# Transposed queries stored by the chunk products and loaded into the sweep's stationary tiles; output reports one step later

## The chip, the core and the metric

The kernel runs on one core of a Trainium2 chip. The core has five engines with queues of their own: PE (matrix products), DVE and ACT (vector and scalar work), POOL (vector work and its own transfers) and SP, which here does nothing but wait and issue transfers. Sixteen DMA engines move the data for all queues. The metric is the device time of one execution in microseconds; the median of several executions is compared.

## The reference

The whole program is a graph network, a feed-forward mixture, a second graph network, and a gated linear attention with expert routing. Only the last part matters here. Each of four experts runs, over the tokens that chose it, a recurrence on a 64 x 64 state per head:

```python
def step(S, x):
    qt, kt, vt, bt, gt = x
    S = S * jnp.exp(gt)[..., None, None]
    kv = jnp.einsum('bhk,ebhkv->ebhv', kt, S)
    delta = (vt[None] - kv) * bt[..., None]
    S = S + kt[None, :, :, :, None] * delta[..., None, :]
    ot = jnp.einsum('bhk,ebhkv->ebhv', qt * scale, S)
    return (S, ot)
```

Keys `kt` and queries `qt` are normalised projections of the token, `gt` a decay, `bt` a step size. There are 10000 tokens, 8 heads, and each token goes to two experts.

## The kernel before

All arithmetic is in float32. The projections write one row per token and expert choice to the table `rows`: 512 columns of keys, 512 of queries, 8 of decays, then 512 of values. Rows of one expert lie behind each other, padded, in 160 chunks of 128 rows. Two stages work on the chunks.

**The products** (`chunk_products`, line 1678) treat chunks independently, in a ring of four buffers. Per chunk SP loads keys, queries and decays into `f_comp` (line 1723). PE transposes the keys and then the queries into the two tiles `f_turned` (line 1828), ACT copies each into `f_bq` (line 1873), and PE multiplies keys with keys and keys with queries, by half chunks of 64 (line 1835). POOL spreads the decays (line 1789), PE sums them (`f_dsum`, line 1853), ACT takes the exponential, DVE applies it to the products (lines 1918 to 1925), and SP stores the results as `bk` and `aq` (lines 1727, 1728). SP then waits until the stores of two chunks earlier have landed and reports their buffers free (`out_free`, line 1733). Beside this POOL inverts the triangular 32 x 32 blocks of the first group of 32 chunks (lines 1949, 1951).

**The sweep** (`recur`, line 1983) walks over the chunks in order and carries the state `c_S`. Nearly all tiles exist twice, index `u` for even and odd chunks. Step n on PE: `read(0)` multiplies the stationary tile `c_wq` with the state for the first half of chunk n-1; the products of `c_X` with the inverse `c_td` for chunk n (line 2239); `write(0)`; a transpose of the next inverse (`turn`); four transposes of the queries of chunk n from `c_comp` (line 2249); `read(1)`; `below`; four transposes of solved keys (line 2262); `write(1)`; `close`; the outputs (line 2273). In `c_wq` slots 1 and 2 hold transposed queries (copied by ACT, line 2316), slots 0 and 3 the negated solved keys (line 2323). DVE takes what was read (`take`), adds the output of an older chunk into `c_O`, and advances the state in four pieces behind each `write` (`advance`, line 2357); at the end it scales the keys into `c_kd` (line 2374). POOL scales the keys into `c_X` (`prepare`, line 2139) and inverts the blocks of the group after next.

SP carries all loads of the sweep in one queue, in program order; each `hold` is a wait for an engine. One step is: inverse `c_tt`, four `c_ad`, values into `c_X`, the chunk's row `c_comp`, two stores of `c_O` to `orows`, then a wait until these two have landed, and the load `c_qk` of the chunk of the next step:

```python
if d:
    hold(sp, K, oready, n + 1)
    for s in range(2):
        sp.dma_start(orows[...], O[u][halfs[1 - s]]).then_inc(o_out[u], 16)
if d and b:
    sp.wait_ge(o_out[u], i * 32)
    sp.nop().then_inc(o_free, 1)
if m and b:
    hold(sp, K, ofull, n)
    load_q(n + 1, 1 - u)
```

At the end of each group of 32 chunks SP also loads the blocks of a later group, 1 MB in each of four steps, and POOL stores the inverses.

Of the kernel before, what the change touches and what calls it, by code (L numbers as in the profile page):

```python
# [11 lines left out]
D = 512  # L12
# [11 lines left out]
H = 8  # L24
DK = 64
CH = 128
# [1651 lines left out]
def chunk_products(nc, K, rows, g, gall, keep, bk, aq, inv):  # L1678
# [8 lines left out]
    with ExitStack() as ctx:  # L1687
        P = Pools(nc, ctx, "f")
        comp = [P.sb(f"comp{j}", [128, CKQ]) for j in range(JB)]
        bq = [P.sb(f"bq{u}", [128, 4, 2, 128]) for u in range(2)]  # L1690
# [28 lines left out]
        with nc.Block() as block:  # L1719
            @block.sync  # L1720
            def _(sp):
# [97 lines left out]
            def _(pe):  # L1819
                pe.wait_ge(made, 1)  # L1820

                def step(i, j, a, b):
                    c, u = i * JB + j, j % 2
# [7 lines left out]
                    def product(p):  # L1831
                        for s in range(2):
                            for hh in range(2):
                                h = halfs[hh]
                                m = pe.matmul(kq[1 - u][hh][halfs[s], p], bq[1 - u][h, p, 0, halfs[s]],
                                              bq[1 - u][h, p, :, halfs[s]], start=True, stop=True)
# [28 lines left out]
            def _(act):  # L1865
                def step(i, j):
# [3 lines left out]
                    act.wait_ge(kfull, c + 1)  # L1870
                    for n in range(2):
                        act.wait_ge(tfull, c * 2 + n + 1)
                        act.activation(bq[u][:, :, n, :], turned[n][:].rearrange("p (a b) -> p a b", a=4), ACT.Copy).then_inc(tfree, 1)
# [18 lines left out]
            def _(dve):  # L1892
                for s, n in ((tfree, 2), (kfree, 2), (kfull, 2), (dfull, JB), (dec_ready, 2), (out_free, JB), (dec_free, JB)):
# [19 lines left out]
                def step(i, j, b):  # L1913
                    c, u = i * JB + j, j % 2
                    if b:
# [5 lines left out]
                        dve.wait_ge(kfull, c + 2)  # L1921
# [61 lines left out]
def recur(nc, K, rows, g, bk, aq, inv, orows):  # L1983
# [8 lines left out]
    with ExitStack() as ctx:  # L1992
        P = Pools(nc, ctx, "c")
        two = lambda name, shape: [P.sb(f"{name}{u}", shape) for u in range(2)]
        comp = two("comp", [128, CKQ])
# [18 lines left out]
        c_in, q_in, t_in, x_in, d_in = P.sems("c_in"), P.sems("q_in"), P.sems("t_in"), P.sems("x_in"), P.sems("d_in")  # L2014
        (zeroed, turned, turned_ready, crossfull, cross_ready, lowfull, td_ready, pool_ready, kd_ready, afull, uwready, qfull, qready, wfull, wready,
         usfull, uready, sfull, sready, oqready, ofull, oready, o_free) = (P.sem(n) for n in (
            "zeroed", "turned", "turned_ready", "crossfull", "cross_ready", "lowfull", "td_ready", "pool_ready", "kd_ready", "afull", "uwready", "qfull",
            "qready", "wfull", "wready", "usfull", "uready", "sfull", "sready", "oqready", "ofull", "oready", "o_free"))
# [25 lines left out]
        with nc.Block() as block:  # L2044
            @block.sync
            def _(sp):
# [17 lines left out]
                def step(i, u, m, b, d, more):  # L2064
                    n = i * 2 + u
                    if more:
# [5 lines left out]
                        hold(sp, K, afull, n * 2 + 2)  # L2072
# [20 lines left out]
                for u in range(2):  # L2093
                    load_d(u, u)
                    load_x(u, u)
                    load_q(u, u)
                sp.dma_start(orows[NP:NP + 128, :], K.zero[:, 0:D]).then_inc(dumped, 16)
                step(0, 0, True, False, False, True)
                step(0, 1, True, True, False, True)
                for n in range(NGR):  # L2100
                    lo = 1 if n == 0 else 0
# [26 lines left out]
            def _(pool):  # L2128
# [5 lines left out]
                def prepare(i, u):  # L2134
# [3 lines left out]
                    hold(pool, K, qfull, k + 1)  # L2138
# [528 lines left out]
```

## Time and profile before

| | us |
|---|---|
| three runs | 6977.80, 6984.58, 6997.93 |
| median | 6984.58 |
| the profiled execution | 6996.85 |
| its span in the trace | 6995.2 |
| products, 160 chunks | 3847 to 4503 |
| sweep, 160 chunks | 4503 to 6365 |

Over the span PE is busy 6099.6 us (87%), DVE 3840.7 (55%), POOL 2373.7 (34%), ACT 2148.7 (31%). Such shares are means over stages with different limits; the trace is read stage by stage. Releasers of a wait are inferred, and an engine that waits is only of interest where somebody waits for it in turn. SP has no busy time in the profile; what shows it at work are the times at which it issues, and its own list of waits.

### The profile page before, as it was taken

What the parts mean: (1) busy time and instruction counts of PE and PEld (TensorE: products, weight loads), DVE (VectorE), ACT (ScalarE), POOL (GpSimd) and SP (SyncE); (2) the same over time, 40 slices, a digit from 0 to 9 for tenths busy, and PEclk for the clock granted to TensorE, in tenths of its full rate; (3) what the DMA queues carried; (4) which work ended last, traced back from release to release, by engine and by line L of the source; (5) the groups of instructions that cost most, each with busy time, mean ns of one, the idle gap of its engine ahead of it and who ended that gap; (6) DMA issues with size and microseconds to landing.
All of it is one profiled execution on the core that took longest, in us unless ns stands there. A gap on an engine that the chain in (4) does not pass through costs nothing. (4 is left out here: it accounts for less than half of the span.)

```text
span 6995.2 us, 147292 instructions
## 1 busy us (share of the span) xinstructions
PE 6099.6 (87%) x47474; PEld 3595.3 (51%) x47474; DVE 3840.7 (55%) x9991; ACT 2148.7 (31%) x4278; POOL 2373.7 (34%) x1494
## 2 busy tenths in 40 slices
PE   4998999999865999899998788788888888887999
PEld 1443444444322444434443555577778777775444
DVE  3775444554343455476666577454545454555555
ACT  1332111111111222211111555454545454552222
POOL 2552000000086000022222388474747556103431
PEclk8999999999987999999999899898988899998999
DMA  8876444443178677445554888746464555545664
GB/s 218 175 172 158 131 119 124 124 119 107 53 152 162 170 190 192 144 167 173 177 176 158 294 283 281 215 131 170 132 173 133 158 147 142 148 133 159 187 176 130
DMA packets 841839, 1145.67 MB, mean 164 GB/s; under 512 B 439761, under 2 KB 496121, under 8 KB 839114
## 3 DMA queue, kind: packets, MB, share of 16 engines
q1 hardware_dynamic: 617498, 803.25, 40.7%
q0 software_dynamic: 220576, 318.70, 17.4%
q10 hardware_dynamic: 3600, 22.06, 1.1%
q14 instruction: 128, 1.05, 0.1%
q8 instruction: 37, 0.61, 0.0%
HBM read 635.73 MB, written 507.21 MB: 163 GB/s over the span
## 5 line engine op out<-in xcount | busy, mean ns | idle before, releaser
L1568 PE MATMUL e_proj<-e_w,e_feat 128*125 128x512 f32 x1920 | 830.5, 596 | 32.9 <-DMA e_feat<-h3T 17.0
L1568 PEld LDWEIGHTS e_proj<-e_w,e_feat 128*125 128x125 f32 x1920 | 362.4, 189 | 499.8 <-issue 482.8
L2239 PE MATMUL c_banks<-c_X,c_td 128*128 128x128 f32 x2560 | 416.0, 330 | 129.7 <-POOLq L2140 128.7
L2357 DVE SCALAR_TENSOR_TENSOR c_S<-c_S,kg_total,c_sg 128x64 f32<-128x64 f32 x1280 | 273.9, 276 | 462.5 <-PE c_sg L2227 462.5
L1951 POOL TENSOR_TENSOR kg_inverse<-kg_inverse,kg_tmp 128x480 f32<-128x480 f32 (+31 forms) x186 | 489.9, 2634 | 28.3 <-issue 2.9
L1949 POOL TENSOR_TENSOR kg_tmp<-kg_blocks,kg_inverse 128x480 f32<-128x480 f32 (+31 forms) x186 | 442.6, 2380 | 52.8 <-issue 28.2
L2239 PEld LDWEIGHTS c_banks<-c_X,c_td 128*128 128x128 f32 x2560 | 382.3, 237 | 148.5 <-issue 142.6
L2139 POOL TENSOR_TENSOR c_X<-c_comp,kg_gamma 128x512 f32<-128x512 f32 x160 | 169.5, 1059 | 822.2 <-DMA c_comp<-rows 795.1
L2349 DVE TENSOR_TENSOR c_U<-c_uw,c_us 64x512 f32<-64x512 f32 x320 | 219.2, 685 | 384.8 <-PE c_us L2216 384.6
L1605 POOL DMA_INDIRECT rows<-e_row,e_ix x160 | 225.4, 1408 | 602.1 <-issue 337.4
L2216 PE MATMUL c_us<-c_S,c_wq 64*128 64x64 f32 x5120 | 388.0, 294 | 10.7 <-issue 9.8
L2310 ACT ACTIVATE c_uw<-c_banks 128x512 f32<-128x512 f32 x320 | 191.1, 597 | 646.8 <-PE c_banks L2239 646.8
L823 POOL DMA_DIRECT2D table<-k_zero x42 | 31.6, 757 | 1022.7 <-PE b_turned L834 1018.2
L2216 PEld LDWEIGHTS c_us<-c_S,c_wq 64*128 64x128 f32 x5120 | 344.1, 201 | 53.1 <-issue 45.1
L849 PE MATMUL b_acc<-bw_wdown,b_hid 128*125 128x512 f32 x800 | 356.9, 593 | 0.0
L872 PE MATMUL b_up<-b_featC,bw_wup 128*128 128x500 f32 x800 | 347.0, 586 | 0.0
L390 PE MATMUL a_acc<-a_w,a_feat 128*125 128x512 f32 x640 | 290.0, 609 | 55.9 <-DVE a_xin L337 55.9
L593 PE MATMUL n_total<-n_gath,n_eq 125*125 125x512 f32 x400 | 214.2, 700 | 124.9 <-DVEq L557 91.2
L2491 PE MATMUL g_pg<-g_wg,g_feat 128*125 128x512 f32 x640 | 291.5, 599 | 35.3 <-DMA g_feat<-h3T 22.1
L855 PE MATMUL b_acc<-bw_w,b_featB 128*125 128x512 f32 x640 | 297.8, 610 | 21.3 <-DVE b_x L999 20.6
L1593 ACT ACTIVATE e_row<-e_proj 125x512 f32<-125x512 f32 x240 | 126.0, 598 | 619.1 <-PE e_proj L1568 564.1
L1217 PE MATMUL d_acc<-dw_w,d_hid 128*125 128x512 f32 x640 | 291.6, 599 | 0.8 <-ACT d_hid L1274 0.8
(374 smaller groups left out, 11536.8 us busy)
## 6 DMA issues: line engine op xcount, KB each, us to landing
f_comp<-rows SPq DMA_DIRECT2D x160, 516.0 KB
c_comp<-rows SPq DMA_DIRECT2D x160, 516.0 KB
table<-k_zero POOLq DMA_DIRECT2D x42, 1024.0 KB, 6.7
bk<-f_pk SPq DMA_DIRECT2D x160, 256.0 KB
aq<-f_pq SPq DMA_DIRECT2D x160, 256.0 KB
c_X<-rows SPq DMA_DIRECT2D x160, 256.0 KB
c_qk<-aq SPq DMA_DIRECT2D x160, 256.0 KB
orows<-c_O SPq DMA_DIRECT2D x320, 128.0 KB, 3.7
```

What stands on the lines that cost most here:

```text
L390: m = pe.matmul(acc[g % 2][0:R, :], feat[:, k, g * R:(g + 1) * R], w1[:, k, :], start=(k == 0), stop=(k == KC - 1))
L849: pe.matmul(acc[g % 2][0:R, :], hid[:, h, g * R:(g + 1) * R], wdown[:, h, :], start=(h == 0), stop=False)
L855: m = pe.matmul(acc[g % 2][0:R, :], featB[:, k, g * R:(g + 1) * R], w2[:, k, :], start=(k == 0), stop=(k == KC - 1))
L872: m = pe.matmul(up[h % 2][:, 0:GR], wup[:, k, h * 128:(h + 1) * 128], featC[:, k, :], start=(k == 0), stop=(k == KC - 1))
L1217: m = pe.matmul(acc[g % 2][0:R, :], hid[:, k, g * R:(g + 1) * R], w2[:, k, :], start=(k == 0), stop=(k == KC - 1))
L1568: m = pe.matmul(proj[g % 2][j][:], feat[u][:, k, g * R:(g + 1) * R], wt[:, j, k, :], start=(k == 0), stop=(k == KC - 1))
L1949: eng.tensor_tensor(t, B[:, 0:m, h0:h1, m:m + 1].to_broadcast(shape), r[:, m:m + 1, h0:h1, m:32].to_broadcast(shape), ALU.mult)
L1951: eng.tensor_tensor(r[:, 0:m, h0:h1, m:32], r[:, 0:m, h0:h1, m:32], t, ALU.subtract)
L2216: mm = pe.matmul(us[:, v, p * DK:(p + 1) * DK], wq[w][halfs[v], p, 2 * s:2 * s + 2, :].rearrange("p a i -> p (a i)"), S[s][halfs[v], p], s ...
L2239: mm = pe.matmul(yb[j][:, h, :], td[u][:, 4 * j + h, :], X[u][:, 4 * j + h, :], start=True, stop=True)
L2357: dve.scalar_tensor_tensor(S[1 - s][:, p, :], S[s][:, p, :], g.total[:, bass.ds(r * 8 + s * 4 + p, 1)], sg[:, s, p, :], ALU.mult, ALU.add) ...
L2491: mm = pe.matmul(pg[g % 2][:], feat[u][:, k, g * R:(g + 1) * R], wg[:, k, :], start=(k == 0), stop=(k == KC - 1))
```

## The change

The products keep both transposed tiles of a chunk in one tile `kq_T` of a ring of four (before: `bq`, two of them), and SP stores its query half as the new table `qt`. ACT therefore waits until the buffer of four chunks earlier has been stored (`out_free`), ahead of its copies. In the sweep a new load `load_w` brings a chunk's transposed queries from `qt` directly into slots 1 and 2 of `c_wq`; PE's `read(0)` waits for it. The four query transposes, ACT's copy of them and the semaphores `qfull` and `qready` go; where they were waited for, `afull` and `wready` stand. The chunk's row `c_comp` is loaded with the 512 key columns only. SP's wait for the output stores now concerns the stores of the step before, and stands ahead of this step's stores. DVE scales the keys (`c_kd`) ahead of `advance(1)` instead of behind it.

```diff
 def chunk_products(...):
-        bq = [P.sb(f"bq{u}", [128, 4, 2, 128]) for u in range(2)]
+        kq_T = [P.sb(f"kqT{j}", [128, 2, 4, 128]) for j in range(JB)]
...
                 def leave(c, j):
+                    sp.wait_ge(tfree, c * 2 + 2 + 2)
+                    sp.dma_start(qt[bass.ds(c, 1), :, :].rearrange("a p n -> p (a n)"), kq_T[j][:, 1].rearrange("p q i -> p (q i)")).then_inc(p_out[j], 16)
                     sp.wait_ge(p_ready, c + 1)
...
-                    sp.wait_ge(p_out[j], (i + 1) * 32)
+                    sp.wait_ge(p_out[j], (i + 1) * 48)
...
                     act.wait_ge(kfull, c + 1)
+                    act.wait_ge(out_free, c + 1)
                     for n in range(2):
                         act.wait_ge(tfull, c * 2 + n + 1)
-                        act.activation(bq[u][:, :, n, :], ...
+                        act.activation(kq_T[j][:, n], ...
...
 def recur(...):
-        comp = two("comp", [128, CKQ])
+        comp = two("comp", [128, D])
...
-                    sp.dma_start(comp[u][:], rows[bass.ds(c * CH, CH), 0:CKQ]).then_inc(c_in[u], 16)
+                    sp.dma_start(comp[u][:], rows[bass.ds(c * CH, CH), 0:D]).then_inc(c_in[u], 16)
+
+                def load_w(c, u):
+                    sp.dma_start(wq[u][:, :, 1:3, :].rearrange("p q s i -> p q (s i)"), line(qt[bass.ds(c, 1), :, :]).rearrange("p (q i) -> p q i", q=4)).then_inc(w_in[u], 16)
...
                         hold(sp, K, pool_ready, n + 1)
-                        hold(sp, K, qfull, n + 3)
                         hold(sp, K, kd_ready, n + 1)
                         load(n + 2, u)
+                    if d and b and left:
+
+                        sp.wait_ge(o_out[1 - u], (i if u else i - 1) * 32)
+                        sp.nop().then_inc(o_free, 1)
                     if d:
                         hold(sp, K, oready, n + 1)
...
-                    if d and b:
-                        sp.wait_ge(o_out[u], i * 32)
-                        sp.nop().then_inc(o_free, 1)
                     if m and b:
                         hold(sp, K, ofull, n)
                         load_q(n + 1, 1 - u)
+                        load_w(n + 1, 1 - u)
...
                         if s == 0:
                             pe.wait_ge(wready, r + 2)
+                            pe.wait_ge(w_in[w], (i + u) * 16)
...
-                    if m:
-                        pe.wait_ge(wready, n + 1)
-                        for p in range(4):
-                            mm = pe.transpose(qw[:, p, :], comp[u][:, D + p * 128:D + (p + 1) * 128], K.ident[:])
-                        mm.then_inc(qfull, 1)
                     if b:
                         read(1)
...
-                    if m:
-                        act.wait_ge(qfull, n + 1 + 2)
-                        act.activation(wq[u][:, :, 1:3, :], qw[:].rearrange("p q (s i) -> p q s i", s=2), ACT.Copy).then_inc(qready, 1)
...
                         take(1)
-                        advance(1)
                     if m:
...
                         dve.tensor_tensor(kd[u][:], heads(comp[u][:, 0:D]), wide(g.rest[:, bass.ds(n, 1), :]), ALU.mult).then_inc(kd_ready, 1)
+                    if b:
+                        advance(1)
```

SP's queue in one step of the sweep, here a step at a group's end where it is written out (the loop has the same transfers in the same order). Before:

```order
L2054 DMA c_tt<-inv 128x256
L2062 DMA c_ad<-bk 128x1x32 x4
L2057 DMA c_X<-rows 128x8x64
L2051 DMA c_comp<-rows 128x1032
L2081 DMA orows<-c_O 64x512 x2
L2048 DMA c_qk<-aq 128x512
```

After:

```order
L2057 DMA c_tt<-inv 128x256
L2068 DMA c_ad<-bk 128x1x32 x4
L2063 DMA c_X<-rows 128x8x64
L2054 DMA c_comp<-rows 128x512
L2090 DMA orows<-c_O 64x512 x2
L2051 DMA c_qk<-aq 128x512
L2060 DMA c_wq<-qt 128x4x128
```

The chunk's row is half as wide and a seventh kind of transfer stands behind `c_qk`; the wait for the stores, which is no row of its own, stood behind them and stands ahead of them now.

PE in one step of the sweep, between the first and the second write of the state (`c_us` is what `read` fills, `c_sg` what `write` fills). Before:

```order
L2227 MATMUL c_sg<-c_U,c_kd 64x64 x8
L2177 MATMUL c_banks<-k_ident,c_tt 128x128 x2
L2249 MATMUL c_qw<-k_ident,c_comp 128x128 x4
L2216 MATMUL c_us<-c_S,c_wq 128x64 x8
L2188 MATMUL c_banks<-c_turned_t,c_ad 32x32 x16
L2262 MATMUL c_qw<-k_ident,c_uw 128x128 x4
```

After:

```order
L2238 MATMUL c_sg<-c_U,c_kd 64x64 x8
L2187 MATMUL c_banks<-k_ident,c_tt 128x128 x2
L2227 MATMUL c_us<-c_S,c_wq 128x64 x8
L2198 MATMUL c_banks<-c_turned_t,c_ad 32x32 x16
L2268 MATMUL c_qw<-k_ident,c_uw 128x128 x4
```

Between `turn` and `read(1)` the four transposes of the queries are gone; the rest keeps its order.

## Rows read from the trace of the kernel before

**Rows 1.** Windows by stage; columns: stretch, length, busy by engine (count), clock, DMA.
```profile
core 0: us, PE busy (x) PEld busy (x) DVE busy (x) ACT busy (x) POOL busy (x), PEclk, DMA share, GB/s
3847.00:4503.00 656.00, 514.85 (x6752) 354.30 (x6752) 415.49 (x815) 328.74 (x703) 409.05 (x305) 0.93 0.88 277
4503.00:6365.00 1862.00, 1594.30 (x29758) 1423.61 (x29758) 957.12 (x2240) 930.43 (x2080) 944.84 (x456) 0.88 0.54 146
```

**Rows 2.** Windows in the products: first all engines, then DVE's line 1918, one per chunk.
```profile
3880.00:3980.00 100.00, 100.00 (x1422) 69.95 (x1420) 76.50 (x166) 66.32 (x143) 34.12 (x32) 1.00 1.02 349
...
3880.00:3980.00 100.00, 29.62 (x34) 1.00 1.02 349
4020.00:4360.00 340.00, 121.86 (x91) 0.98 0.88 280
4420.00:4460.00 40.00, 10.16 (x13) 0.97 0.93 313
```

**Rows 3.** SP's own waits in the sweep: waiter, releaser, us in total, times, longest.
```profile
SPq L2084 <- DMA orows<-c_O: 548.4, 159, 5.4
```

**Rows 4.** Timeline of SP, one step of the sweep: start, length of issue.
```profile
6022.09 0.34 SPq L2048 DMA_DIRECT2D c_qk<-aq  x1
...
6023.29 2.92 SPq L2062 DMA_DIRECT2D c_ad<-bk  x4
...
6028.08 1.31 SPq L2081 DMA_DIRECT2D orows<-c_O  x2
6033.04 0.34 SPq L2048 DMA_DIRECT2D c_qk<-aq  x1
```

**Rows 5.** Windows in the sweep, DVE's line 2374 alone (one per step), clock, DMA.
```profile
6019.60:6305.30 285.70, 18.14 (x25) 0.92 0.49 133
5983.00:6019.60 36.60, 4.15 (x4) 1.00 0.58 163
6305.30:6341.20 35.90, 3.22 (x4) 1.00 0.59 168
4798.40:4876.50 78.10, 4.58 (x5) 0.74 0.79 208
5174.10:5248.40 74.30, 3.95 (x5) 0.70 0.80 216
5550.40:5629.10 78.70, 4.62 (x5) 0.72 0.79 210
5930.50:5973.50 43.00, 3.44 (x3) 0.76 0.78 208
```

**Rows 6.** Waits of the engines in the sweep.
```profile
PE c_banks L2239 <- POOLq L2140: 128.7, 100, 5.4
```

**Rows 7.** Timeline in the sweep: a chunk's load is issued, POOL's work on it starts.
```profile
5708.79 0.34 SPq L2051 DMA_DIRECT2D c_comp<-rows  x1
...
5713.84 1.04 POOL L2139 TENSOR_TENSOR c_X<-c_comp,kg_gamma 128x512 f32<-128x512 f32 x1 [2.77 <-DMA c_comp<-rows]
```

**Rows 8.** The page's transfers: issues, KB each, median us to landing where given.
```profile
f_comp<-rows SPq DMA_DIRECT2D x160, 516.0 KB
...
bk<-f_pk SPq DMA_DIRECT2D x160, 256.0 KB
...
orows<-c_O SPq DMA_DIRECT2D x320, 128.0 KB, 3.7
```

**Rows 9.** Timeline of a quick step: DVE's advance, PE's query transposes and read(1).
```profile
6005.77 0.85 DVE L2357 SCALAR_TENSOR_TENSOR c_S<-c_S,kg_total,c_sg 128x64 f32<-128x64 f32 x4 [0.58 <-PE c_sg L2227]
6005.82 0.60 PE L2249 MATMUL c_qw<-k_ident,c_comp 128*128 128x128 f32 x4
...
6006.36 0.44 PE L2216 MATMUL c_us<-c_S,c_wq 64*128 64x64 f32 x4
```

**Rows 10.** Timeline of POOL: the largest elimination in a group.
```profile
5405.40 3.88 POOL L1949 TENSOR_TENSOR kg_tmp<-kg_blocks,kg_inverse 128x2048 f32<-128x2048 f32 x1 [0.47 <-issue]
5409.42 4.56 POOL L1951 TENSOR_TENSOR kg_inverse<-kg_inverse,kg_tmp 128x2048 f32<-128x2048 f32 x1
```

**Rows 11.** SP's waits in the products, 3900 to 4440 us.
```profile
SPq L1733 <- DMA aq<-f_pq: 0.5, 2, 0.3
```

More of the change, by code:

```diff
@@ L1677, with chunk_products @@
 halfs = [slice(0, SUB), slice(SUB, 128)]
-def chunk_products(nc, K, rows, g, gall, keep, bk, aq, inv):
+def chunk_products(nc, K, rows, g, gall, keep, bk, aq, qt, inv):
     JB = 4
@@ L1834, in product @@
                                 h = halfs[hh]
-                                m = pe.matmul(kq[1 - u][hh][halfs[s], p], bq[1 - u][h, p, 0, halfs[s]],
-                                              bq[1 - u][h, p, :, halfs[s]], start=True, stop=True)
+                                m = pe.matmul(kq[1 - u][hh][halfs[s], p], kq_T[v][h, 0, p, halfs[s]],
+                                              kq_T[v][h, :, p, halfs[s]], start=True, stop=True)
                         return m
@@ L1870, in step @@
                     act.wait_ge(kfull, c + 1)
+                    act.wait_ge(out_free, c + 1)
                     for n in range(2):
                         act.wait_ge(tfull, c * 2 + n + 1)
-                        act.activation(bq[u][:, :, n, :], turned[n][:].rearrange("p (a b) -> p a b", a=4), ACT.Copy).then_inc(tfree, 1)
+                        act.activation(kq_T[j][:, n], turned[n][:].rearrange("p (a b) -> p a b", a=4), ACT.Copy).then_inc(tfree, 1)
                     act.wait_ge(dec_free, c + 1)
@@ L1892, in _ @@
             def _(dve):
-                for s, n in ((tfree, 2), (kfree, 2), (kfull, 2), (dfull, JB), (dec_ready, 2), (out_free, JB), (dec_free, JB)):
+                for s, n in ((tfree, 2), (kfree, 2), (kfull, JB), (dfull, JB), (dec_ready, 2), (out_free, JB), (dec_free, JB)):
                     dve.drain().then_inc(s, n)
@@ L1980, in shares, with recur @@
     return out
-def recur(nc, K, rows, g, bk, aq, inv, orows):
+def recur(nc, K, rows, g, bk, aq, qt, inv, orows):
     with ExitStack() as ctx:
@@ L2062, in load_d, with step @@
                             sp.dma_start(ad[u][:, s, b, :], bk[bass.ds(c, 1), first[s], 32 * H + 128 * b:32 * H + 128 * b + 128].rearrange("a p (e i) -> (a e) p i", e=4)).then_inc(d_in[u], 16)
-                def step(i, u, m, b, d, more):
+                def step(i, u, m, b, d, more, left=True):
                     n = i * 2 + u
@@ L2071, in step @@
                         load_d(n + 2, u)
-                        hold(sp, K, afull, n * 2 + 2)
+                        hold(sp, K, afull, n * 2 + 2 + 3)
                         load_x(n + 2, u)
                         hold(sp, K, pool_ready, n + 1)
-                        hold(sp, K, qfull, n + 3)
                         hold(sp, K, kd_ready, n + 1)
                         load(n + 2, u)
+                    if d and b and left:
+                        sp.wait_ge(o_out[1 - u], (i if u else i - 1) * 32)
+                        sp.nop().then_inc(o_free, 1)
                     if d:
@@ L2099, in _ @@
                 step(0, 1, True, True, False, True)
+                step(1, 0, True, True, True, True, False)
+                step(1, 1, True, True, True, True)
                 for n in range(NGR):
-                    lo = 1 if n == 0 else 0
+                    lo = 2 if n == 0 else 0
                     with sp.Fori(0, GB - 3 - lo) as i:
@@ L2137, in prepare @@
                     hold(pool, K, c_in[u], (i + 1) * 16)
-                    hold(pool, K, qfull, k + 1)
+                    hold(pool, K, afull, k * 2 + 1)
                     pool.tensor_tensor(X[u][:, :, DK:2 * DK], heads(comp[u][:, 0:D]), wide(g.gamma[:, bass.ds(k, 1), :]), ALU.mult)
@@ L2337, in _ @@
                 dve.wait_ge(zeroed, 1)
-                for sem, n in ((qfull, 2), (sfull, 9), (uready, 3), (oready, 2), (uwready, 2), (wready, 1), (oqready, 1), (sready, 4),
+                for sem, n in ((afull, 3), (sfull, 9), (uready, 3), (oready, 2), (uwready, 2), (wready, 1), (oqready, 1), (sready, 4),
                                (o_free, 2), (b_ready, 1)):
@@ L2632, in program @@
                 gall = Pools(nc, until_gates, "ka").sb("gall", [128, NCH, H])
-                chunk_products(nc, K, rows, g, gall, keep, bk, aq, inv)
-            recur(nc, K, rows, g, bk, aq, inv, orows)
+                chunk_products(nc, K, rows, g, gall, keep, bk, aq, qt, inv)
+            recur(nc, K, rows, g, bk, aq, qt, inv, orows)
         finish(nc, K, h3T, x3, orows, a, weights, pos, out)
```

19 lines of the change are left out of this document (10 added, 9 removed).

## The prediction

> **What bounds the kernel now.** The profiled execution took 6996.85 us (span 6995.2). I read first the busy time by stage: the change touches only the products, 3847 to 4503 us, and the sweep, 4503 to 6365 us [rows 1]. All other stages are left out of the sum, since nothing in them moves.
>
> In the products the transfers are dense: DMA share 0.88 over the whole stage, and 1.02 at 349 GB/s in the 100 us from 3880 [rows 1, 2]. In those 100 us 34 chunks pass, 2.94 us each, and in the 40 us from 4420 another 13 at 3.08 us; PE is busy for all of the first 100 us. In the 340 us from 4020, POOL has its block inversion beside the gates, and 91 chunks take 3.74 us each at share 0.88 [rows 2]. So two engines' work and the DMA engines stand close together, and room in the DMA engines is the scarcest.
>
> In the sweep PE is busy 1594 of 1862 us, which invites the reading that PE is the bound. The queue's own waits say otherwise. SP waits 548.4 us in 159 steps for the output rows it has just stored to land (line 2084), 3.45 us a step, and hardly for anything else [rows 3]. One step of that queue, from one load of `qk` to the next, is 6022.09 to 6033.04: 10.95 us, of which about 3.5 are that wait and 7.5 are issuing, 2.92 of them the four small `ad` loads [rows 4]. SP is never idle by anyone else's doing, so it sets the pace: 25 steps in 285.7 us, 11.43 us each [rows 5]. What it delivers late is then waited for: PE stands 128.7 us for POOL's scaled keys [rows 6], and POOL makes these as soon as the chunk's keys have landed [rows 7]. The counter-proof is in the steps where SP is ahead, behind a group boundary: 4 steps in 36.6 us and 4 in 35.9, 9.06 us each, at a granted clock of 1.00 against 0.92 in the SP-bound stretch [rows 5]. I take that as the pace of the arithmetic.
>
> **The change, part by part.** The sum is made against the profiled time.
>
> *Output report one step later (sweep, SP).* The wait moves from the stores just issued to those of the step before. Landing takes 3.7 us from issue [rows 8], and the report now comes some 8 us after issue, so the wait should be empty. SP's step falls from 10.95 to about 7.5 us. DVE may write an output tile only after that report; it is given about 8 us into a step and needed in the next step's first third, so nothing new waits while SP keeps up.
>
> *New load `c_wq<-qt` (sweep, SP).* One more issue a step, between 0.34 us (`qk`, the same bytes in whole rows) and 0.73 (a quarter of the `ad` group) [rows 4]. I take 0.5, as it is one issue of the first kind with more pieces. SP then needs 8.0 us a step, under PE's 9.06. The narrower chunk load (512 instead of 1032 columns) gives back the bytes that `wq` takes, so the traffic of a step stays the same; at the quicker pace the share rises from 0.49 to about 0.6, as in the fast stretches [rows 5]. The new load is issued at the end of PE's step n and is needed at the head of step n+2, one PE step later, 8.9 us less some 1 us in which SP issues `qk` first. The nearest landing on record is that of a 516 KB chunk: issued at 5708.79, used by POOL at 5713.84, 5.05 us [rows 7]. So it should be there with 2 to 3 us to spare.
>
> *Query transposes and their copy (sweep, PE and ACT).* Four transposes, 0.60 us a step on PE, and one ACT copy of about the same length. They stood where PE must wait anyway: write(0) is followed by DVE's advance of the state, starting 6005.77 and four pieces long (0.85 us); read(1) may start on the first piece, at 6005.77 + 0.21 + about 0.15 for the handover, and it started at 6006.36 [rows 9]. So not 0.60 but about 0.2 us is won; bounds 0 and 0.60. ACT's copy is off the path. The pace becomes 9.06 - 0.2, about 8.9.
>
> *Keys scaled for the write (`kd`) ahead of advance(1) on DVE.* 0.8 us (3.22 for 4) [rows 5] ahead of the state's second advance. PE is then in `close` and the output products, and read(0) comes only after those; cover is about 1 us, so nothing. If the cover is gone it costs up to 0.8 us a step, 114 us over 142 steps. The gain, an earlier chunk load, is counted in the pace.
>
> *POOL.* Its longest elimination step is 1.04 + 3.88 + 4.56 us plus about 0.5 in gaps, 10.0 us [rows 7, 10], above 8.9. Some nine of 32 chunks come near it. Were each late by 0.7 us, four groups would pay 25 us; POOL now gets its keys up to 4 us earlier and can run ahead, so I take 8; bounds 0 and 40.
>
> *Sum for the sweep.* Eighteen steps at the four group boundaries take 78.1, 74.3, 78.7 and 43.0 us, 274 in all, at DMA share 0.79 [rows 5]; there the big block transfers bound, and I give back only 10 of the 62 us that SP waits in them. Eight steps are already fast. The other 134 hold the rest, 1862 - 274 - 72 = 1516 us; of that about 30 us (an estimate, filling and draining at three steps' worth) stays. So after: 134 x 8.9 + 30 + 8 x 8.9 + 264 + 8 = 1566 us, a gain of **296 us**.
>
> *Store of the transposed queries (products).* 160 stores of 256 KB, same form as `bk`. A chunk's traffic goes from 516 + 256 + 256 KB = 1.053 MB to 1.315 MB [rows 8]. At the 349 GB/s of the densest stretch that is 3.77 us a chunk. The 47 chunks of the dense stretches go from 2.98 to 3.77: +37 us. The 91 chunks beside POOL: by rate 3.77 (+0.03), by share 3.74 x 0.88 x 1.25 = 4.11 (+0.37); I take +0.25, as alternating load on POOL leaves gaps: +23. The other 22, about +0.7 each: +15. Together **+75 us**; bounds 0 (all of it hidden) and 0.25 x 0.88 x 656 = 144.
>
> The Trainium skill (DMA: Bandwidth & Descriptors, Specifications) puts the fabric's ceiling at 435 GB/s and the HBM share of one core near 358. By 435, as an estimate, a chunk would need 3.02 us and this part would cost almost nothing; the densest 100 us of this trace moved 349 GB/s at share 1.02, so the trace stands with the lower figure.
>
> *ACT waits for free output tiles before its copies (products).* Behind it on ACT stand the decay exponentials, and PE's next transposes wait for the copies. The wait ends when the stores of four chunks back have landed; SP waits for such a landing only twice, 0.5 us in all, between 3900 and 4440 [rows 11]. With the DMA engines full it will wait more, but then for the same bytes as above. Nothing extra; up to 0.3 us a chunk (48 us) if SP's four issues and DVE's products come in a row before it, which the upper bound above takes in.
>
> Net: -296 + 75 = -221, so 6776 us profiled. The median of the runs shown, 6984.58, is 12 us below the profiled time; on that scale **6765 us**.
>
> **The rivals.**
>
> *SP stays the bound.* Over the whole sweep SP is occupied (1862 - 548) / 160 = 8.2 us a step, with the new issue 8.7; it must also wait in turn for `kd` and for the end of PE's step, and these may not overlap. For: no margin is proven. Against: the loop's 7.5 us. At 9.7 us a step the 142 steps give back 0.8 each: 6880 us.
>
> *The bytes in the products are hidden.* The DMA share is a sum of packet times and may overstate how full the engines are; PE, too, is without a gap in that stretch, and could be the one bound there. Then the 75 us fall away: 6690 us. The ceiling of 435 GB/s in the Trainium skill (DMA: Bandwidth & Descriptors, Specifications) would lead here.
>
> *Slower than before: transposed queries arrive late.* Before, queries lay in the chunk tile long before use; now the head of every PE step waits for a load issued one step earlier. It decides from a landing of about 8 us and eats the whole net gain (221 / 142 = 1.6 us a step) from 9.5 us. At 10.5 us a step would be 11.5: 142 x 2.6 = +370, 7135 us. Against it: 5.05 us for twice the bytes.
>
> *The lagged report still waits.* If landings under the denser traffic took over 8 us, SP would stand as before: only 0.2 x 142 = 28 us gained against 75 lost, 7030 us. Against it: 3.7 us.
>
> **How the numbers follow.** Forecast 66%, own range 6700 to 6840 (products +20 to +144, pace 8.7 to 9.2). SP bound 14%. Bytes hidden 10%. Late queries 5%. Report still waiting 3%. The remaining 2% lie within 0.3% (21 us), about what a measurement of this kernel can tell from no change. The first three are faster: 0.90; slower 0.08; same 0.02. The range, 6680 to 6890, takes in the forecast, the hidden bytes and the SP bound.
>
> **What would show it.** Right: SP's wait for `orows` near nothing; steps of `kd` 8.9 us apart over long stretches at a granted clock near 1.00; POOL no longer waiting hundreds of us for the keys; the stage of products at 730 us, with 3.8 us a chunk in its dense stretches. Wrong: SP waiting for the stores of the step before; PE's read(0) waiting for `c_wq`; steps at 9.7 us with SP without idle time; or products growing by more than 144 us, which would mean that ACT's new wait is a chain of its own.

## The result, and the profile after

The changed kernel takes 6784.29 us (median of 3 runs, 6781.0 to 6792.58) against 6984.58: a ratio of 0.9713, 95% interval [0.9686, 0.9739]. Its profiled run took 6792.58 us, span 6791.0, so 204 us less than the profiled run before, where 221 were forecast; on the scale of the medians the forecast was 6765. The total is close and its two terms are not: the products cost far less than predicted and the sweep gave far less.

Windows by stage (products, sweep, the stage after) of the changed kernel; the columns are those of [rows 1], which are the rows of before:

```profile
core 0: us, PE busy (x) PEld busy (x) DVE busy (x) ACT busy (x) POOL busy (x), PEclk, DMA share, GB/s
3844.00:4517.00 673.00, 539.65 (x6750) 346.07 (x6750) 408.61 (x815) 337.02 (x701) 405.83 (x305) 0.93 0.96 332
4517.00:6161.00 1644.00, 1483.06 (x29120) 1314.33 (x29120) 1037.26 (x2240) 836.07 (x1920) 967.11 (x457) 0.92 0.64 165
```

The products went from 656 to 673 us (+17; predicted +75), the sweep from 1862 to 1644 (-218; predicted -296).

**The products.** Windows of the changed kernel, then the line of VectorE that runs once per chunk (its count is what matters) in the same two stretches, then the longest engine wait of the stage (waiter, releaser, us, times, longest):

```profile
3880.00:3980.00 100.00, 95.83 (x1261) 59.94 (x1260) 63.91 (x152) 61.55 (x129) 31.29 (x30) 1.00 1.04 396
4060.00:4380.00 320.00, 269.36 (x3602) 175.62 (x3602) 237.00 (x426) 176.82 (x363) 273.02 (x185) 0.99 1.00 350
...
L1921 DVE TENSOR_TENSOR f_dec<-f_dec,kg_steps x30: 691/692/966, 3882.1 to 3978.3; 128x512 f32<-128x512 f32 x30
...
L1921 DVE TENSOR_TENSOR f_dec<-f_dec,kg_steps x86: 691/1192/2555, 4059.8 to 4379.2; 128x512 f32<-128x512 f32 x86
...
ACT f_kqT L1876 <- SPq L1735: 230.2, 150, 7.4
```

Against [rows 2]: where the transfers are dense a chunk went from 2.94 to 3.33 us (30 in 100), not to 3.77, since the DMA engines moved 396 GB/s at a share of 1.04, where they had moved 349 at 1.02. Beside POOL's elimination a chunk still takes 3.72 us (86 in 320; 3.74 before), now at a share of 1.00 and 350 GB/s in place of 0.88 and 280. ACT waits 230 us for free output tiles. What this wait costs by itself no run separates, but at 396 GB/s the 1.315 MB of a chunk take 3.32 of the 3.33 us, so beside the bytes little is left for it.

**SP and the loads in the sweep.** Waits in the sweep of the changed kernel, SP's own first (SPq is SP's queue, POOLq POOL's instruction stream):

```profile
SPq L73 <- DVE c_kd L2376: 199.4, 117, 6.0
...
SPq L2086 <- DMA orows<-c_O: 4.0, 2, 3.0
...
PE c_us L2227 <- DVE c_S L2360: 86.8, 207, 2.8
...
PE c_banks L2250 <- POOLq L2150: 5.0, 3, 1.8
PE c_us L2227 <- DMA c_wq<-qt: 2.4, 1, 2.4
```

The 548.4 us of [rows 3] are 4.0, the 128.7 us of [rows 6] are 5.0. SP now waits for others (`kd`, which lets it reload the chunk tile), and so is no longer the bound. The transposed queries are waited for once, 2.4 us. PE's new wait is for VectorE's state.

**The steps.** Windows with the line of `kd` alone, one per step, as in [rows 5]: three boundaries and a short one, then an undisturbed stretch, one step at half clock, and four steps beside the elimination:

```profile
4788.90:4854.40 65.50, 4.32 (x5) 0.71 0.94 240
5119.20:5183.40 64.20, 4.40 (x5) 0.79 0.94 238
5472.80:5538.80 66.00, 4.71 (x5) 0.74 0.86 223
5791.00:5827.10 36.10, 2.14 (x3) 0.76 0.90 237
5817.70:6009.70 192.00, 14.13 (x21) 1.00 0.65 168
6009.70:6023.10 13.40, 0.67 (x1) 0.64 0.54 133
4955.40:4996.60 41.20, 12.21 (x4) 1.00 0.58 146
```

The 18 boundary steps take 231.8 us instead of 274. The undisturbed pace is 192.0 / 21 = 9.14 us, at a granted clock of 1.00; its steps alternate between 8.9 and 9.35. Twelve single steps outside the boundaries take 13.4 to 14.2 us, like the sixth row, whose granted clock is 0.64 over the whole step; and beside the elimination a step takes 10.3 us, with `kd` at 12.21 / 4 = 3.05 us in place of 0.67.

The seventh row in the timeline, VectorE and POOL first, then PE (start, length, [idle before, releaser]; "issue" stands where the engine waited for nothing that the profile shows):

```profile
4954.24 3.92 POOL L1952 TENSOR_TENSOR kg_tmp<-kg_blocks,kg_inverse 128x1976 f32<-128x1976 f32 x1 [0.18 <-issue]
...
4955.50 3.20 DVE L2376 TENSOR_TENSOR c_kd<-c_comp,kg_rest 128x512 f32<-128x512 f32 x1
4958.63 0.84 DVE L2360 SCALAR_TENSOR_TENSOR c_S<-c_S,kg_total,c_sg 128x64 f32<-128x64 f32 x4
...
4956.51 1.15 PE L2279 MATMUL c_banks<-c_U,c_qk 64*64 64x64 f32 x32
4959.04 1.17 PE L2227 MATMUL c_us<-c_S,c_wq 64*128 64x64 f32 x16 [1.39 <-DVE c_S L2360]
```

`kd` starts while POOL is at work and ends at 4958.70, 0.54 us behind POOL's end at 4958.16. The state's advance stands behind `kd` now, so PE ends its output products at 4957.66 and stands 1.39 us. VectorE's operations that read PSUM beside the same POOL operation keep their length (0.69 us for `c_U` at 4954.17, 0.68 for `c_oq` at 4954.89). The Trainium skill (SBUF — State Buffer, Who interferes with whom) has this as a rule: an operation on VectorE with both inputs in SBUF contends with one on GpSimd that reads SBUF, and whichever comes second stands until the first is done. The trace agrees, 3.20 us against 0.67. The rule would have spoken against this change, and I had not weighed it.

The sixth row in the timeline of PE, the same two kinds of products in a step at full clock and in the next:

```profile
6002.84 1.17 PE L2227 MATMUL c_us<-c_S,c_wq 64*128 64x64 f32 x16 [0.26 <-issue]
6003.96 2.05 PE L2250 MATMUL c_banks<-c_X,c_td 128*128 128x128 f32 x16
...
6013.70 1.97 PE L2227 MATMUL c_us<-c_S,c_wq 64*128 64x64 f32 x16
6015.60 3.78 PE L2250 MATMUL c_banks<-c_X,c_td 128*128 128x128 f32 x16
```

From 6009.2 to 6019.3 the granted clock is 0.50, that is 1.2 instead of 2.4 GHz, and the products take nearly twice their time. PE waited for nobody in it. Before it fell it had been at work for 21 steps with gaps of 0.2 to 0.3 us. The prediction has no term for this.

### The profile page after: what moved, and what is told of

Same layout as the page of the kernel before. It is cut to its first block and busy times, and to the rows that moved or that the text cites. A ratio compares the mean times of both kernels' runs of the same rounds, so it can differ in the third digit from the quotient of the medians.

```text
span 6791.0 us, 146332 instructions
## 1 busy us (share of the span) xinstructions
PE 6014.6 (89%) x46834; PEld 3476.9 (51%) x46834; DVE 3913.8 (58%) x9991; ACT 2062.9 (30%) x4118; POOL 2396.4 (35%) x1494
## 5 line engine op out<-in xcount | busy, mean ns | idle before, releaser
L1954 POOL TENSOR_TENSOR kg_inverse<-kg_inverse,kg_tmp 128x480 f32<-128x480 f32 (+31 forms) x186 | 512.7, 2756 | 28.3 <-issue 2.9
L2227 PEld LDWEIGHTS c_us<-c_S,c_wq 64*128 64x128 f32 x5120 | 357.9, 196 | 149.9 <-issue 144.2
L2250 PE MATMUL c_banks<-c_X,c_td 128*128 128x128 f32 x2560 | 377.7, 308 | 5.9 <-POOLq L2150 5.0
L2250 PEld LDWEIGHTS c_banks<-c_X,c_td 128*128 128x128 f32 x2560 | 345.2, 217 | 18.4 <-issue 5.4
```

The source lines that it names most:

```text
L1954: eng.tensor_tensor(r[:, 0:m, h0:h1, m:32], r[:, 0:m, h0:h1, m:32], t, ALU.subtract)
L2227: mm = pe.matmul(us[:, v, p * DK:(p + 1) * DK], wq[w][halfs[v], p, 2 * s:2 * s + 2, :].rearrange("p a i -> p (a i)"), S[s][halfs[v], p], s ...
L2250: mm = pe.matmul(yb[j][:, h, :], td[u][:, 4 * j + h, :], X[u][:, 4 * j + h, :], start=True, stop=True)
```

## The experiments

Ratios are to the kernel before, run beside each group on the same chip; groups ran on different chips, so ratios are compared, not microseconds. 0.001 is 7 us.

**1. The report as before.** The changed kernel, SP waiting for its own stores.

```diff
-                    if d and b and left:
-                        sp.wait_ge(o_out[1 - u], (i if u else i - 1) * 32)
-                        sp.nop().then_inc(o_free, 1)
                     if d:
                         ...stores of O[u]...
+                    if d and b:
+                        sp.wait_ge(o_out[u], i * 32)
+                        sp.nop().then_inc(o_free, 1)
```

> The changed kernel, with one thing undone: SP waits again for the output rows that it has just stored, not for those of the step before. Theory (the lagged report is the whole gain of the sweep): SP is the bound again, at 3.45 us of waiting a step plus an issue time of 7.5 + 0.6 for the load of the transposed queries, 11.5 us a step, so the sweep takes 1862 to 1940 us against 1644, and the whole 7000 to 7080 us, no faster than the kernel before. Rival (the gain comes from transposes and narrower loads, and the report was beside other work): within 40 us of the changed kernel's 6784.

Measured 6917.06 us, ratio 0.9896 [0.9881, 0.9911]: between the two expectations. SP's wait and the page's transfers of this run:

```profile
SPq L2089 <- DMA orows<-c_O: 304.4, 157, 4.9
...
c_comp<-rows SPq DMA_DIRECT2D x160, 256.0 KB
...
orows<-c_O SPq DMA_DIRECT2D x320, 128.0 KB, 2.7
```

SP waits 1.94 us a step (304.4 / 157), not the 3.45 of [rows 3]: the stores land after 2.7 us, not 3.7 [rows 8]. They stand directly behind the chunk load in SP's queue, and this load is half as wide now. So the report is not the whole gain of the sweep. Whether the narrower load is what brings the rest, experiment 2 asks.

**2. The same with the wide chunk load.** Of its 1032 columns only the 512 of the keys are read.

```diff
-        comp = two("comp", [128, D])
+        comp = two("comp", [128, CKQ])
...
-                    sp.dma_start(comp[u][:], rows[bass.ds(c * CH, CH), 0:D]).then_inc(c_in[u], 16)
+                    sp.dma_start(comp[u][:], rows[bass.ds(c * CH, CH), 0:CKQ]).then_inc(c_in[u], 16)
```

> The changed kernel with SP waiting for its own stores again, as in the run before with that edit (6917 us, 1.9 us of waiting a step where the kernel before had 3.45), and with the chunk load 1032 columns wide again; the columns beyond the keys are read by nobody. Theory (the narrower load, issued just ahead of the stores, is what let these land after 2.7 us instead of 3.7): landing back to 3.5 to 3.8 us, the wait back above 3 us a step, steps of about 11.5 us, 7030 to 7080 us. Rival (the stores land earlier for another reason): 6917 within 20.

Measured 7077.93 us, ratio 1.0119 [1.0102, 1.0136], as the theory had it:

```profile
SPq L2089 <- DMA orows<-c_O: 484.8, 156, 4.8
...
c_comp<-rows SPq DMA_DIRECT2D x160, 516.0 KB
...
orows<-c_O SPq DMA_DIRECT2D x320, 128.0 KB, 3.5
```

The wait is 3.11 us a step again (484.8 / 156), the landing 3.5. So with SP as the bound the narrower load is worth 0.0223, some 156 us. Of this the prediction had said only that the traffic of a step stays the same; what counted was which bytes stand ahead of the stores: a step of experiment 1 moves about as many bytes as one of the kernel before, and its stores land after 2.7 us against 3.7. Lagging the report then brings 0.9896 to 0.9713, 128 us more.

**3. The lagged report alone,** on the kernel before, by the lines of experiment 1 the other way round.

> The kernel before with the lagged report alone: query transposes stay in the sweep, the chunk load stays 1032 columns wide, the scaled keys stay behind advance(1), nothing is stored in the products. Theory (the transposes cost nothing in the sweep, the store costs 17 us in the products, the scaled keys ahead of advance(1) cost up to 35): 6735 to 6770 us, faster than the changed kernel; steps alternate at about 8.8 and 9.3 us where nothing disturbs. Rival (the prediction's: a step is 0.2 us longer with the transposes, 28 us in 142 steps, up to 0.6 us, 85 us): 6785 to 6850.

Measured 6722.63 us, ratio 0.9616 [0.9603, 0.9629]: 0.0097 or 68 us better than the whole change. The other parts together cost. The sweep between the first and the last of a chunk's main products (columns as in [rows 1]), here:

```profile
4498.00:6063.00 1565.00, 1447.55 (x29510) 1290.57 (x29510) 1105.73 (x2214) 925.60 (x2068) 960.56 (x452) 0.97 0.64 172
```

and the same stretch of the changed kernel:

```profile
4525.00:6146.00 1621.00, 1470.27 (x28871) 1303.37 (x28872) 1026.53 (x2213) 831.22 (x1909) 961.55 (x452) 0.92 0.64 166
```

With 640 matmuls more the sweep is 56 us shorter and PE's busy time 23 us less, at a granted clock of 0.97 and not 0.92. That put the clock among the suspects.

**4. `kd` behind advance(1) again,** on the changed kernel.

```diff
-                    if m: ...kd[u]...
                     if b:
                         advance(1)
+                    if m: ...kd[u]...
```

> The changed kernel with the scaled keys kd behind advance(1) again, as before the change. Theory (kd is held until the elimination operation that runs on POOL at that time ends, up to 4.6 us, and advance(1) and PE's read(0) stand behind it; at its old place 1.5 us more of cover lies before DVE is needed): the steps of 9.5 to 11 us beside the elimination fall back to 9.1, 25 to 35 us less, 6750 to 6760. Rival (these steps are as long because of POOL's own chain of scaled keys and eliminations, and kd is only a bystander): 6784 within 8 us. Second rival (kd at its old place makes the chunk load and so POOL late): over 6800.

Measured 6829.28 us (6811.52 to 6884.57), ratio 0.9772 [0.9747, 0.9797]: 41 us slower than the change, where I had expected some 30 us less. Its sweep:

```profile
4530.00:6238.00 1708.00, 1566.57 (x28876) 1391.41 (x28878) 1045.99 (x2214) 832.05 (x1912) 952.71 (x452) 0.85 0.61 157
```

The clock is 0.85 (this profiled run is the slowest of the five, 6884.57 us; over their whole span the five show 0.927 to 0.937, the three of the changed kernel 0.943 to 0.946). By the number the second rival would be right, but not by its mechanism: PE waits 4.0 us for POOL's scaled keys here and 5.0 in the changed kernel, and POOL waits 496 us for chunk loads against 482.

**5. Four transposes a step put back,** of the chunk's keys, read by nobody, at the place of the query transposes; first on the changed kernel, then with `kd` behind advance(1).

```diff
                         turn(i + u, w)
+                    if m:
+                        pe.wait_ge(wready, n + 1)
+                        for p in range(4):
+                            mm = pe.transpose(qw[:, p, :], comp[u][:, p * 128:(p + 1) * 128], K.ident[:])
+                        mm.then_inc(again, 1)
                     if b:
                         read(1)
...
+                        hold(sp, K, again, n + 1)
                         hold(sp, K, kd_ready, n + 1)
                         load(n + 2, u)
```

> The changed kernel with work added: four transposes a step, of the chunk's keys, stand on TensorE where the query transposes stood before the change; nothing reads what they write. Theory (the transposes lay where TensorE waits anyway, and without them its granted clock falls to half for some 10 us at a time: 0.92 over the sweep of the changed kernel, 0.97 with the report alone): the granted clock of the sweep rises to 0.96 or 0.97, the sweep gets 30 to 50 us shorter although work was added, 6735 to 6755 us. Rival (the clock falls for another reason, such as the load of the transposed queries, and a transpose costs what it lasts): 0.2 to 0.6 us a step more, 6815 to 6870 us, clock at 0.92.

> The changed kernel with the same four transposes a step added and the scaled keys behind advance(1): against the kernel with the scaled keys behind alone (6829 us, clock 0.85 in the profiled sweep) only the transposes differ; against the report alone (6723 us, clock 0.97) it has the store in the products, the load of the transposed queries and no copy on ScalarE. Theory (transposes keep the clock): clock 0.96 or 0.97, 6730 to 6755 us, some 90 less than without the transposes. Rival (the load of the transposed queries makes the steps long): 6830 or more.

Measured: 6791.72 us, ratio 0.9698 [0.9676, 0.9720], for the first, which is the changed kernel within the uncertainty, so the expected gain of 30 to 50 us did not come; and 6748.91 us, ratio 0.9649 [0.9636, 0.9662], for the second, 0.0123 or 86 us less than experiment 4 with work added. The sweep of the first:

```profile
4531.00:6154.00 1623.00, 1489.70 (x29508) 1333.12 (x29509) 1033.89 (x2214) 830.58 (x1909) 963.52 (x451) 0.94 0.64 165
```

and of the second:

```profile
4520.00:6098.00 1578.00, 1460.61 (x29512) 1303.59 (x29514) 1079.79 (x2214) 831.15 (x1910) 960.52 (x452) 0.96 0.66 170
```

Clock 0.96 against 0.85, and over the whole span 0.951 to 0.955 in all five runs against the 0.927 to 0.937 of experiment 4. Undisturbed steps at full clock last the same in both, 8.9 and 9.3 us in turn; what differs is how much of the sweep runs at half clock. What the transposes cost is seen between two writes of the state, at full clock. Without them (changed kernel, VectorE's row first):

```profile
5988.55 0.86 DVE L2360 SCALAR_TENSOR_TENSOR c_S<-c_S,kg_total,c_sg 128x64 f32<-128x64 f32 x4 [0.58 <-PE c_sg L2238]
...
5987.72 0.68 PE L2238 MATMUL c_sg<-c_U,c_kd 64*64 64x64 f32 x16
5988.33 0.44 PE L2187 MATMUL c_banks<-k_ident,c_tt 128*128 128x128 f32 x2
5988.98 1.17 PE L2227 MATMUL c_us<-c_S,c_wq 64*128 64x64 f32 x16 [0.21 <-DVE c_S L2360]
5990.41 0.36 PE L2198 MATMUL c_banks<-c_turned_t,c_ad 32*32 32x32 f32 x32 [0.26 <-issue]
```

With them (the first of the two kernels of this experiment):

```profile
5990.73 0.68 PE L2239 MATMUL c_sg<-c_U,c_kd 64*64 64x64 f32 x16
5991.35 0.44 PE L2188 MATMUL c_banks<-k_ident,c_tt 128*128 128x128 f32 x2
5991.62 0.60 PE L2261 MATMUL c_qw<-k_ident,c_comp 128*128 128x128 f32 x4
5992.15 1.11 PE L2228 MATMUL c_us<-c_S,c_wq 64*128 64x64 f32 x16
5993.44 0.36 PE L2199 MATMUL c_banks<-c_turned_t,c_ad 32*32 32x32 f32 x32 [0.18 <-issue]
```

From the start of the write to that of the products with `ad`: 2.69 us without, 2.71 with. 0.60 us of work costs 0.02; over all such stretches at full clock, 134 in each kernel, the median is 2.70 us in both. Without it read(1) starts 0.16 us earlier and is then longer (its pieces follow VectorE's four), and the gap behind it grows from 0.18 to 0.26. Only the gap of 0.21 us ahead of read(1) is new.

**6. The same four transposes later,** behind the products with `ad`, `kd` behind advance(1).

```diff
                         turn(i + u, w)
-                    if m: ...four transposes of the keys...
                     if b:
                         read(1)
...
                         below(i + u, w, n + 1)
+                    if m: ...four transposes of the keys...
```

> The same four added transposes a step as in the run with them and the scaled keys behind advance(1) (ratio to before 0.965), at another place: behind the products with `ad`, where TensorE waits for nobody, and so ahead of write(1). Theory (what holds the clock is the work on TensorE, wherever it stands; at its old place it is also hidden): clock of the sweep 0.95 or more, but some 0.3 to 0.6 us of each transpose group now lie on the path of a step, 50 to 90 us more than at the old place, ratio 0.972 to 0.978. Rival (it is the gap between write(0) and read(1) that lets the clock fall): clock 0.85 as without the transposes, and 50 to 90 us on top of that kernel's 6829, ratio 0.985 to 0.990.

Measured 6902.15 us, ratio 0.9861 [0.9830, 0.9892]: the rival. Its sweep:

```profile
4520.00:6244.00 1724.00, 1594.72 (x29508) 1423.71 (x29509) 1041.15 (x2214) 830.71 (x1909) 950.05 (x452) 0.88 0.61 156
```

The same work at this place leaves the clock at 0.88 (0.931 to 0.944 over the whole span of the six runs), and undisturbed steps alternate between about 9.4 and 9.76 us, 0.43 more each. So it isn't the amount of work on PE that held the clock in experiments 3 and 5, but its place between write(0) and read(1).

**7. `kd` off VectorE:** eight activations on ScalarE at the end of its step; on the changed kernel, on that with the transposes put back, and on the report alone.

```diff
                         place(w, (2, 3))
                         close_out(w, n + 1)
+                    if m:
+                        act.wait_ge(c_in[u], (i + 1) * 16)
+                        for h in range(H):
+                            mm = act.activation(kd[u][:, h, :], comp[u][:, h * DK:(h + 1) * DK], ACT.Copy, scale=g.rest[:, bass.ds(n, 1), h])
+                        mm.then_inc(kd_ready, 1)
```

> The changed kernel with kd made by ScalarE at the end of its step, eight activations with a scale for each head, in place of the one operation on VectorE. Theory (VectorE's operation with both operands in SBUF is held by POOL): nothing on VectorE lasts over 0.9 us in the sweep any more, the steps beside the elimination fall to 9.1 us as far as POOL keeps up, 30 to 40 us less, 6745 to 6755; the eight activations, 0.2 us each as an estimate, fit into ScalarE's idle time of some 2 us at the end of its step. Rival (ScalarE becomes late with its copies of the products): over 6800. Rival (kd is a bystander): 6784 within 8.

> The changed kernel with the four transposes added at the old place and the scaled keys made by ScalarE. Theory (with the transposes holding the clock, kd on VectorE ahead of advance(1) is what is left to cost: the run with the transposes alone has ratio 0.970, behind advance(1) 0.965): with kd off VectorE altogether 0.961 to 0.963, the report alone with kd on ScalarE (0.958) plus 15 us for the store. Rival (kd does not matter once the clock is held): 0.970.

> The kernel before with the lagged report, and with the scaled keys kd made by ScalarE at the end of its step (eight activations) in place of VectorE's one operation. Theory (with the clock at 0.97, what is left above the pace are the 28 steps of 9.8 to 10.5 us beside the elimination, in which kd waits on VectorE for POOL): these fall to 9.1, 20 to 30 us less than the report alone, 6693 to 6703. Rival (those steps are POOL's own chain): 6723 within 8. Second rival (ScalarE, which also copies the queries here, comes late with the products' copies): over 6735.

Measured: 6800.39 us, ratio 0.9729 [0.9712, 0.9746], no gain on the changed kernel; 6734.10 us, ratio 0.9630 [0.9618, 0.9643], with the transposes; 6704.40 us, ratio 0.9582 [0.9569, 0.9595], on the report alone, the quickest of all; the last two are as their theories had it. The line of `kd` with least, median and longest time in ns, in the changed kernel and in the first of these:

```profile
L2376 DVE TENSOR_TENSOR c_kd<-c_comp,kg_rest x160: 671/946/4618, 4518.1 to 6150.1; 128x512 f32<-128x512 f32 x160
```

```profile
L2333 ACT ACTIVATE c_kd<-c_comp,kg_rest x1280: 331/333/350, 4535.2 to 6143.7; 128x64 f32<-128x64 f32 x183
```

The sweep of the first and of the second:

```profile
4527.00:6138.00 1611.00, 1474.11 (x28869) 1307.71 (x28869) 811.11 (x2056) 1132.42 (x3181) 931.46 (x451) 0.91 0.65 167
4520.00:6078.00 1558.00, 1448.37 (x29520) 1293.02 (x29522) 811.92 (x2056) 1134.10 (x3183) 932.67 (x452) 0.97 0.67 172
```

On ScalarE nothing is held, 0.33 us each. With the transposes in place `kd` ahead of advance(1) costs 0.9698 - 0.9649 = 34 us against its old place and 0.9698 - 0.9630 = 48 us against ScalarE; a part of this may come through the clock, which is 0.94 in the sweep of the first of these kernels and 0.96 and 0.97 in the others. Without them neither edit gains: where the hold of `kd` went, half-clock steps stand (0.91 in the sweep of the first). The two costs are not independent, and a test of one alone misleads.

**8. The store in the products alone,** on the kernel before.

> The kernel before with the store of the transposed queries in the products alone; the sweep is that of before and does not read them. Theory (the DMA engines move 396 GB/s with the store where they moved 349 without it, and beside POOL's elimination they have room): 15 to 20 us more than before, 7003 to 7008. Rival (the prediction's rate of 349 GB/s): 75 us more, 7063. Second rival (hidden altogether): 6988 within 6.

Measured 7017.49 us, ratio 1.0021 [1.0011, 1.0032]: 15 us, the theory. Its products, first to last chunk and into the sweep's first products:

```profile
3865.00:4536.00 671.00, 541.81 (x6809) 346.80 (x6810) 413.41 (x803) 337.45 (x706) 401.19 (x306) 0.94 0.97 333
```

The same stretch before is 650 us at a share of 0.88 and 279 GB/s.

**9. Four steps a pass of the loop,** on the quickest kernel of experiment 7.

```diff
-            with eng.Fori(0, NB - 2) as i:
-                for u in range(2):
-                    step(i + 1, u, True, True, True, True)
+            with eng.Fori(0, (NB - 2) // 2) as i:
+                for k in range(2):
+                    for u in range(2):
+                        step(i * 2 + k + 1, u, True, True, True, True)
```

> The kernel before with the lagged report and the scaled keys made by ScalarE (ratio 0.958), with the loops of TensorE, ScalarE and VectorE over four steps a pass instead of two. Theory (undisturbed steps alternate between 8.9 and 9.33 us, the longer one where the loop turns): every second of these 0.43 us goes, some 39 of them, 17 us less, ratio 0.955 to 0.957; steps in the trace read 8.9, 8.9, 8.9, 9.3. Rival (the alternation belongs to the two tile buffers, not to the loop): still 8.9 and 9.3 in turn, ratio 0.958; or the longer body makes fetching of instructions slower, above 0.960.

Measured 6714.90 us, ratio 0.9596 [0.9583, 0.9608]; no gain. Undisturbed steps read 8.89, 8.89, 8.89, 9.4, so the alternation is the loop's turn, not the buffers'. But 24 undisturbed steps take 216.2 us, 9.01 each, against 22 in 199.5, 9.07, and that little did not reach the whole. Where it goes I did not follow.

## Why the prediction was right in its total and wrong in two terms

*SP stops being the bound, and its new issue costs 0.5 us:* right, the issue a little longer. The wait is 4.0 us, the issue took 0.63 and 0.64, and SP waits for `kd` instead.

*Queries arrive in time:* right, 2.4 us in one wait. The rivals that rested on a late load or a late report are out.

*"So not 0.60 but about 0.2 us is won", pace 8.9:* wrong. Taking the transposes out won nothing: the pace at full clock is 9.14, and experiment 5 shows 0.02 us between with and without. The prediction counted only the earlier start of read(1), some 0.2 us. It came as 0.16 (the handover, put at 0.15 from no row, was 0.2 us in that step), but read(1) then lasted 0.06 us longer and the gap behind it was 0.08 longer, so nothing was left. The 0.24 us between 9.14 and 8.9 are 34 us in 142 steps.

*The clock,* a missing term, and the bound of 0 for the gain from the transposes was wrong with it: taking them out could also cost time. The pace was read where the clock was 1.00 and used for the whole sweep, although [rows 5] gave 0.92 in the plain stretch. Before, SP's wait hid most of a half-clock step: the longest steps outside the boundaries, without the first and the last, took 12.5 to 13.2 us, 1.1 to 1.8 above the pace of 11.43. Now each of the twelve costs 13.4 - 9.1 = 4.3 us, about 52 us together. That four transposes at this place hold the clock up is shown by three pairs of kernels that differ in them alone: the sweep's clock is 0.92, 0.85 and 0.91 without and 0.94, 0.96 and 0.97 with them (`kd` ahead, behind and on ScalarE), and 0.88 with them at the later place of experiment 6. In time the first pair gives nothing clear of the uncertainty, the second 86 us and the third 69. That they do it by filling the gap ahead of read(1) is inferred: no run fills this gap in another way.

*"`kd` ahead of advance(1)... cover is about 1 us, so nothing":* wrong. The cover was about right, as in the undisturbed stretch, where `kd` lasts 0.67 us, read(0) waits for nobody; the length was not. I took the 0.8 us of [rows 5], read where `kd` rarely met POOL's elimination: before, 28 of the 160 lasted over 1 us and none over 2.3. At the new pace 78 do, up to 4.6 us. With the transposes in place that costs 34 to 48 us.

*Boundaries:* they gave 42 us (274 to 231.8), not 10; an error the other way. *POOL:* PE waits 5 us for it, near the 8 taken.

The sweep then adds up from the profile: 231.8 for the boundaries, 142 x 9.14 = 1298, about 52 for the half-clock steps; 62 of the 1644 us remain for filling and draining, for steps that a half-clock stretch only touches and for those held by `kd`. Predicted were 1566, 78 us less.

*The store, +75 us:* wrong in size. It is 17 us in the stage, 15 alone. The step that failed is the rate: 349 GB/s was taken for the ceiling because the share stood at 1.02. The share was no measure of it, as 396 GB/s went through at 1.04. The prediction had set the two figures of the Trainium skill (DMA: Bandwidth & Descriptors, Specifications), 358 GB/s for one core's memory and 435 for the fabric, beside this row and had sided with the lower; 396 is above it. Beside POOL the term of +0.25 us a chunk was 0: there the elimination sets the pace (POOL is busy 273 of the 320 us). In its products the rival that hid the bytes was nearly right.

An error of 58 us in the products and one of 78 in the sweep nearly cancelled. The mechanism of the gain, SP's wait, was right; that the total fits so well is luck, and says little about its terms. Of the 68 us by which the report alone beats the whole change, some 45 go with the transposes put back and `kd` behind advance(1) (0.9713 to 0.9649); 23 remain, and 15 of these are the store.

**Open.** Why the changed kernel holds the clock better (0.92) than the one with `kd` behind (0.85), both with the gap empty; and what of PE's work decides it, as stretches of the changed kernel ran 192 us at 2.4 GHz with the same gaps.

## What to carry to other kernels

Cost each part of a change alone against the bound that stands after it: here one reordered wait on a queue was worth more by itself than the whole change, and the narrower load, worth 156 us while SP was the bound, shows no gain once the wait is gone (0.9649 with it, the store and the new load in experiment 5, 0.9616 without them in experiment 3, where the store alone is worth 0.0021). Work that lies in a wait is not only free, it may be useful; before removing it, look at the granted clock. An operation's length must be read where its new neighbours run, not where it stood.

## What the runs showed of the hardware

Work added to TensorE made a kernel faster: four transposes of 0.60 us a step, in a gap, took it from 0.9772 to 0.9649, and the granted clock of its sweep from 0.85 to 0.96 (over the whole span, 0.927 to 0.937 without and 0.951 to 0.955 with them in every run). The same four a little later left it at 0.88. These ran on different chips; on one and the same chip the clock was 0.85 without work at this place and 0.97 with it, on another 0.88 and 0.97, in pairs that differ in more than the transposes.

A store lands by what was queued ahead of it: with a chunk load of 516 KB just before, 128 KB took 3.5 us, with 256 KB 2.7.

The DMA engines moved 396 GB/s over 100 us on one core, at a busy share of 1.04; the share had read 1.02 at 349.
